# Top-2 expert layers: routing spread by DMA instead of TensorE, contraction two places later; weights loaded in turns

## Chip, cores and metric

One core of a Trainium2 chip. The metric is the device time of one execution in microseconds (us); the median of three runs of the kernel before is 5891.85 us.

## What is computed

The input x has 32 sequences of 256 tokens with 128 features (8192 tokens, 64 tiles of 128). Eight layers follow one another, each of the form x = x + f(layernorm(x)): latent attention, top-2 experts (`ffn_b`), small linear attention, the same top-2 experts again with the same weights (`ffn_d`), large linear attention, expert-choice FFN, a delta-rule mixer, expert-choice FFN. The change is in the two top-2 layers and in how all weights are loaded. The top-2 layer of the reference, with 8 experts and an inner width of 128:

```
scores = softmax(xt @ gate_w.T); top_vals, idx = top_k(scores, 2)
xs = xt[:, None, :] * weights[:, :, None]          # the token scaled by its weight
for e in range(8):
    h  = silu(xs @ w1[e].T + b1[e])
    x2 = h @ w2[e].T + b2[e]
    x3 = xs @ w3[e].T + b3[e]
    y += sum(x2 * x3 * (idx == e))
z = (silu(xt @ sw1.T) * (xt @ sw2.T)) @ sw3.T       # the shared part
return y + z
```

## The kernel before

**Layers.** `build` (L2587) keeps x and its statistics in SBUF. A stage `load` takes x in four parts from the SyncE queue (SP) and the constants and all weights from the ScalarE queue, one after the other in the order of `WEIGHTS` (letters A to G: A latent attention, B top-2, C small attention, E large attention, F the expert-choice layers, G the delta mixer). ScalarE waits for all of them (L2626) before the stage ends. Every stage ends with a barrier of all engines (L80), SP among them. Before each layer `finish_stats` (L170) turns sums into mean and 1/std.

**A top-2 layer** (`top2_ffn`, L722) first runs `gate`, which normalizes and transposes all tokens into `xT_all` and makes the logits, and `softmax8`, whose hook `top2` (L736) ranks the eight scores of each token on VectorE, keeping `picked_all` (0 or 1) and `g_all` (the weight, 0 where not picked). The main stage then walks over 16 iterations of 512 tokens (two sequences) in a loop.

**One iteration.** Features lie on partitions and tokens on columns, so a token's weight has to stand on all 128 partitions. `spread_expert` (L810) does this on TensorE: per expert four transposes of the broadcast weight into `GB` and four bf16 matmuls of the broadcast mask into `MB`. VectorE multiplies the tokens by `GB` into `xs` (`scale`, L914); ScalarE copies `MB` out (`masks`, L884). `expand_x` (L828) and `expand_h` (L837) multiply by w3 and w1 into PSUM `X` and `H` (two buffers each), ScalarE applies Silu with the bias b1 (L899), `contract` (L842) multiplies by w2, back into the buffer of `H` that Silu has read. VectorE forms t1 = (X + b3) * mask (`third`, L921), y = (H + b2) * t1 (`second`, L930) and adds y into `ysum` (L951). Two shared places of the same shape (weights sw2, sw1) come ahead of the experts; their product `hz` (L938) is contracted at the end (L865), `ysum` is added with the identity (L870), and VectorE adds the sum to x and takes its statistics (`residual`, L149).

**Order.** It is written out by hand for each engine, with counting semaphores. TensorE's order for step n is `contract(n)`, `expand_x(n + 2)`, `spread_expert(n + 1)`, `expand_h(n + 2)`; shared places are n = 0 and 1. A new iteration's first expansions come after the last one's identity matmuls.

Of the kernel before, what the change touches and what calls it, by code (L numbers as in the profile page):

```python
# [19 lines left out]
P = 128  # L20
D = 128
T = 256
# [147 lines left out]
def finish_stats(sh, name):  # L170

    nc = sh.nc
    with Stage(nc, name) as st:
# [548 lines left out]
def top2_ffn(sh, w, name):  # L722
# [5 lines left out]
    nc, NE, NS = sh.nc, 8, sh.seqs  # L728
    with ExitStack() as ctx:
# [3 lines left out]
        picked_all = keep("picked_all", [P, sh.tiles, NE])  # L733
        gate(sh, name + "_gate", w["B_gateT"], g_all, xT_all)

        def top2(st):  # L736

            half = sh.tiles // 2
            better, equal = st.sb("better", [P, half, NE, NE]), st.sb("equal", [P, half, NE, NE])
            rank = st.sb("rank", [P, half, NE])  # L740

            def run(vec, c):
                for b in range(2):
# [9 lines left out]
                    picked = picked_all[:, b * half:(b + 1) * half, :]  # L753
                    c.link(vec.tensor_scalar(picked, rank[:], 1.5, None, ALU.is_lt))
                    c.link(vec.tensor_tensor(g, g, picked, ALU.mult))
# [4 lines left out]
        N2 = 2 * T  # L760
        with Stage(nc, name) as st:
            g, picked = st.sb("g", [P, 4, NE]), st.sb("picked", [P, 4, NE], BF16)
            identb, touch = st.sb("identb", [P, P], BF16), st.sb("touch", [P, 1])
            xs, picked_f = st.sb("xs", [P, 4, N2]), st.sb("picked_f", [P, 2, N2])
            h, hz = st.sb("h", [P, 2, N2]), st.sb("hz", [P, 2, N2])
            t1, y, ysum = st.sb("t1", [P, 2, N2]), st.sb("y", [P, 2, N2]), st.sb("ysum", [P, N2])
            GB, MB, Y = (st.ps(n, 512) for n in ("g_ps", "picked_ps", "y_ps"))
            H = [st.ps("h0_ps", 512), st.ps("h1_ps", 512)]
            X = [st.ps("x0_ps", 512), st.ps("x1_ps", 512)]
            ch = st.chain()  # L770
            ready = st.semaphore("ready", 1)
            staged = st.semaphore("staged", 1)


            STEPS, SH = NE + 2, 2
            spread = st.semaphore("spread", NE, True)
            picked_sb, scaled = st.semaphore("picked_sb", NE, True), st.semaphore("scaled", NE, True)
            x_ps, h_ps = st.semaphore("x_ps", STEPS), st.semaphore("h_ps", STEPS)
            act_done = st.semaphore("act_done", STEPS, True)
            down, d_taken = st.semaphore("down", NE, True), st.semaphore("d_taken", NE, True)  # L780
            x_taken = st.semaphore("x_taken", STEPS, True)
            total = st.semaphore("total", 1)
            out_ps, out_read = st.semaphore("out_ps", 1, True), st.semaphore("out_read", 1, True)

            with nc.Block() as block:

                @block.gpsimd
                def _(pool):
                    pool.memset(touch[:], 0.0)
                    pool.tensor_copy(identb[:], sh.c("ident")).then_inc(ready.sem, 1)  # L790
                    st.give_credits(pool)
                    with pool.Fori(0, NS // 2) as i:
                        pool.wait_ge(spread.sem, spread.last(i))
                        pool.tensor_copy(g[:], g_all[:, bass.ds(4 * i, 4), :])
                        pool.tensor_copy(picked[:], picked_all[:, bass.ds(4 * i, 4), :]).then_inc(staged.sem, 1)

                @block.tensor
                def _(pe):
                    pe.wait_ge(ready.sem, 1)
                    with pe.Fori(0, NS // 2) as i:  # L800
                        xT = xT_all[:, bass.ds(i * N2, N2)]

                        def prev(sig, m, n):

                            if m > 0:
                                pe.wait_ge(sig.sem, sig.now(i, m))
                            else:
                                pe.wait_ge(sig.sem, sig.last(i, m + n))

                        def spread_expert(e):  # L810
                            prev(scaled, e, NE)
                            prev(picked_sb, e, NE)
                            for k in range(4):
                                c = slice(128 * k, 128 * k + 128)
                                pe.transpose(GB[:, c], g[:, k, e:e + 1].broadcast_to([P, P]), sh.c("ident"))
                                ins = pe.matmul(MB[:, c], picked[:, k, e:e + 1].broadcast_to([P, P]), identb[:],  # L816
                                                start=True, stop=True)
                            ins.then_inc(spread.sem, 1)

                        def source(n):  # L820
                            return xs[:, n % 4, :] if n >= SH else xT

                        def expand_x(n):
                            if n >= SH:
                                pe.wait_ge(scaled.sem, scaled.now(i, n - SH + 1))
                            prev(x_taken, n - 1, STEPS)
                            a = w["B_w3T"][:, 128 * (n - SH):128 * (n - SH) + 128] if n >= SH else w["B_sw2T"][:, 128 * n:128 * n + 128]
                            pe.matmul(X[n % 2][:], a, source(n), start=True, stop=True).then_inc(x_ps.sem, 1)  # L828

                        def expand_h(n):  # L830

                            if n in (2, 3):
                                pe.wait_ge(act_done.sem, act_done.now(i, n - 1))
                            else:
                                prev(d_taken, n - 3, STEPS)
                            a = w["B_w1T"][:, 128 * (n - SH):128 * (n - SH) + 128] if n >= SH else w["B_sw1T"][:, 128 * n:128 * n + 128]
                            pe.matmul(H[n % 2][:], a, source(n), start=True, stop=True).then_inc(h_ps.sem, 1)  # L837

                        def contract(n):
                            e = n - SH  # L840
                            pe.wait_ge(act_done.sem, act_done.now(i, n + 1))
                            pe.matmul(H[n % 2][:], w["B_w2T"][:, 128 * e:128 * e + 128], h[:, n % 2, :],  # L842
                                      start=True, stop=True).then_inc(down.sem, 1)

                        for n in range(SH):
                            expand_x(n)
                            expand_h(n)
                            if n == 0:
                                pe.wait_ge(staged.sem, staged.now(i))
                                spread_expert(0)  # L850
                        for n in range(STEPS):
                            if n >= SH:
                                contract(n)
                            if n + 2 < STEPS:
                                expand_x(n + 2)
                                if n + 1 < NE:
                                    spread_expert(n + 1)
                                expand_h(n + 2)

                        pe.wait_ge(out_read.sem, out_read.last(i))  # L860
                        pe.wait_ge(x_taken.sem, x_taken.now(i, SH))
                        for k in range(4):
                            t = slice(128 * k, 128 * k + 128)
                            for s in range(2):
                                pe.matmul(Y[:, t], hz[:, s, t], w["B_sw3T"][:, 128 * s:128 * s + 128], start=(k == 0 and s == 0), stop=False,  # L865
                                          skip_group_check=True)
                        pe.wait_ge(total.sem, total.now(i))
                        for k in range(4):
                            t = slice(128 * k, 128 * k + 128)
                            ins = pe.matmul(Y[:, t], ysum[:, t], sh.c("ident"), start=False, stop=True, skip_group_check=True)  # L870
                        ins.then_inc(out_ps.sem, 1)

                @block.scalar
                def _(act):
                    act.wait_ge(ready.sem, 1)
                    with act.Fori(0, NS // 2) as i:
                        def masks(e):
                            act.wait_ge(spread.sem, spread.now(i, e + 1))

                            if e < 2:  # L880
                                act.wait_ge(x_taken.sem, x_taken.last(i))
                            else:
                                act.wait_ge(x_taken.sem, x_taken.now(i, SH + e - 1))
# [1703 lines left out]
def build(nc, x_in, const_in, weights_in, out):  # L2587
# [3 lines left out]
    with ExitStack() as ctx:  # L2591
# [47 lines left out]
        for n, layer in enumerate(LAYERS):  # L2639
            finish_stats(sh, f"norm{n}")  # L2640
            layer(sh, w)
            if n == 3:
                until_ffn.close()
# [31 lines left out]
```

## Time and profile before

| | |
|---|---|
| median of the runs (5891.5 to 5900.9) | 5891.85 us |
| the profiled execution's own time | 5878.81 us |
| its span, first to last instruction | 5877.1 us |
| TensorE matmul busy | 5129.0 us, 87% |
| VectorE (DVE) busy | 3379.6 us, 58% |
| ScalarE (ACT) busy | 2019.4 us, 34% |
| GpSimd (POOL) busy | 542.5 us, 9% |

The profile is of one execution. PE is TensorE's matmul, PEld its weight load, DVE VectorE, ACT ScalarE; a `q` behind an engine is its sequencer. A float32 matmul is recorded as two instructions, so a line with "x2" is one matmul of the program. A row of the timeline gives start, duration, engine, line, operation, what it writes and reads, the count of merged instructions and, in brackets, the idle time before it and what ended it. Busy shares are means over stages with different limits.

### The profile page before, as it was taken

How to read it: one execution, taken by the hardware profiler on the slowest of the kernel's cores; microseconds unless marked ns; L12 is line 12 of the kernel's file. 1: busy time of each engine (PE TensorE's matmuls, PEld its weight loads, DVE VectorE, ACT ScalarE, POOL GpSimd, SP SyncE). 2: the span in 40 equal slices, each digit the busy share in tenths (PEclk: the TensorE clock that was granted, in tenths of full speed). 3: DMA queues.
4: the chain of work that ended last, by engine and by line, in shares of the span. 5: the costliest groups of instructions: out<-in, count | busy, mean ns of one | idle time of the engine just before them, and what ended most of it. 6: DMA issues, size and time to landing. Idle time of an engine off the chain costs nothing. (4 is left out here: it accounts for less than half of the span.)

```text
span 5877.1 us, 155368 instructions
## 1 busy us (share of the span) xinstructions
PE 5129.0 (87%) x62368; PEld 3462.7 (59%) x62368; DVE 3379.6 (58%) x6442; ACT 2019.4 (34%) x3732; POOL 542.5 (9%) x548
## 2 busy tenths in 40 slices
PE   5999879998969999999999997997877877766997
PEld 2555545455655555888888876775444444435776
DVE  4565566667866665555555544443566666654443
ACT  2444423335633333444444432222222222222222
POOL 2444300001210000000000000000111111110000
PEclk9999879999979999999999988998999899986999
DMA  3000000000000000000000000000000000000001
GB/s 103 0 0 0 0 0 0 0 0 1 0 0 0 0 0 0 0 0 0 0 0 0 0 0 0 0 0 17 19 19 18 15 21 19 19 15 0 0 0 29
DMA packets 38247, 43.53 MB, mean 7 GB/s; under 512 B 6736, under 2 KB 34608, under 8 KB 37552
## 3 DMA queue, kind: packets, MB, share of 16 engines
q1 hardware_dynamic: 32080, 27.90, 1.9%
q10 hardware_dynamic: 5856, 10.77, 0.6%
q8 instruction: 283, 4.64, 0.3%
q14 instruction: 28, 0.23, 0.0%
HBM read 14.96 MB, written 4.19 MB: 3 GB/s over the span
## 5 line engine op out<-in xcount | busy, mean ns | idle before, releaser
L1461 DVE SCALAR_TENSOR_TENSOR large_f<-large_qk_ps,large_e 128x512 f32<-128x512 f32 x257 | 177.8, 692 | 437.5 <-ACT large_e L1421 437.5
L1308 PE MATMUL large_o_ps<-large_v,large_A 128*128 128x65 f32 x3072 | 395.7, 279 | 4.1
L1308 PEld LDWEIGHTS large_o_ps<-large_v,large_A 128*128 128x128 f32 x3072 | 362.2, 192 | 38.2 <-issue 10.8
L496 ACT ACTIVATE latent_probs<-latent_ring 128x1024 f32<-128x1024 f32 x192 | 186.1, 1021 | 222.1 <-PE latent_ring L383 222.1
L1472 DVE TENSOR_TENSOR large_A<-large_scores,large_mask 128x768 f32<-128x768 f32 x256 | 242.9, 949 | 7.3 <-PE large_scores L1308 7.3
L581 DVE TENSOR_REDUCE latent_part<-latent_ring 128x8 f32<-128x1024 f32 x132 | 154.9, 1215 | 148.3 <-PE latent_ring L359 148.3
L1308 PE MATMUL large_scores<-large_f 64*128 64x256 f32 (+1 forms) x2048 | 238.3, 350 | 0.0
L1930 PE MATMUL delta_wide_bank<-delta_xT,delta_wtap 128*128 128x512 f32 x408 | 219.3, 672 | 15.8 <-DVE delta_outs L2320 13.0
L1308 PEld LDWEIGHTS large_scores<-large_f 64*128 64x128 f32 x2048 | 181.5, 186 | 85.9 <-issue 74.2
L1419 ACT ACTIVATE large_neg<-large_qk_ps 128x512 f32<-128x512 f32 x257 | 153.4, 597 | 217.5 <-PE large_qk_ps L1308 217.5
L1430 ACT COPY large_yT<-large_yT_ps 128x256 f32<-128x256 f32 x256 | 95.3, 372 | 357.0 <-PE large_yT_ps L1369 357.0
L1638 PE MATMUL ffn_f_h_ps<-ffn_f_xin,F_w 128*128 128x128 f32 x1024 | 150.7, 292 | 27.4 <-DVE ffn_f_selp L1721 26.6
L539 POOL TENSOR_SCALAR_AFFINE_SELECT latent_probs<-latent_probs 128x1024 f32<-128x1024 f32 x128 | 142.3, 1135 | 348.3 <-ACT latent_probs L496 346.1
L1638 PE MATMUL ffn_h_h_ps<-ffn_h_xin,F_w 128*128 128x128 f32 x1024 | 149.4, 291 | 27.4 <-DVE ffn_h_selp L1721 26.6
L1421 ACT ACTIVATE large_e<-large_neg 128x512 f32<-128x512 f32 x257 | 161.8, 630 | 8.1
L914 DVE TENSOR_TENSOR ffn_b_xs<-ffn_b_xT_all,ffn_b_g_ps 128x512 f32<-128x512 f32 x128 | 88.1, 688 | 131.1 <-PE ffn_b_picked_ps L816 131.1
L914 DVE TENSOR_TENSOR ffn_d_xs<-ffn_d_xT_all,ffn_d_g_ps 128x512 f32<-128x512 f32 x128 | 88.1, 688 | 128.9 <-PE ffn_d_picked_ps L816 128.9
L1915 POOL MEMSET delta_half<- 128x32 f32 x1 | 0.1, 124 | 1718.5 <-POOLq L80 1718.5
L1308 PE MATMUL large_qk_ps<-large_xT,large_wqp 128*128 128x256 f32 x514 | 156.6, 386 | 1.6 <-DVE large_f L1461 1.2
L405 PEld LDWEIGHTS latent_out_ps<-latent_probs,latent_v_pad 128*32 128x32 f32 x3072 | 95.8, 109 | 102.4 <-POOL latent_probs L539 76.1
L884 ACT COPY ffn_b_picked_f<-ffn_b_picked_ps 128x512 f32<-128x512 f32 x128 | 74.9, 585 | 235.5 <-DVE ffn_b_t L921 215.9
L884 ACT COPY ffn_d_picked_f<-ffn_d_picked_ps 128x512 f32<-128x512 f32 x128 | 74.9, 585 | 233.5 <-DVE ffn_d_t L921 215.9
(487 smaller groups left out, 12323.9 us busy)
## 6 DMA issues: line engine op xcount, KB each, us to landing
delta_prod<-delta_v_f SPq DMA_DIRECT2D x272, 70.0 KB
F_w<-F_w_dram ACTq DMA_DIRECT2D x2, 2048.0 KB, 20.0
out_dram<-x SPq DMA_DIRECT2D x1, 4096.0 KB, 15.9
consts<-const_dram ACTq DMA_DIRECT2D x1, 514.5 KB, 3.5
B_w1T<-B_w1T_dram ACTq DMA_DIRECT2D x1, 512.0 KB, 8.4
B_w3T<-B_w3T_dram ACTq DMA_DIRECT2D x1, 512.0 KB, 10.0
B_w2T<-B_w2T_dram ACTq DMA_DIRECT2D x1, 512.0 KB, 11.8
E_wqT<-E_wqT_dram ACTq DMA_DIRECT2D x1, 512.0 KB, 13.4
```

Of the source, the lines that this page charges most:

```text
L496: act.activation(probs[u][:, 8 * p:8 * p + 8, :], pair(T_SLOT[u][p]), ACT.Exp, scale=SCALE).then_inc(expd.sem, 1)
L539: pool.affine_select(at, at, [[0, 8], [1, P]], ALU.is_ge, 0.0, base=0, channel_multiplier=-1).then_inc(masked.sem, 1)
L581: ins = vec.tensor_reduce(out, pair(S_SLOT[u][p]).rearrange("p (j r) t -> p j r t", r=4), AX.X, ALU.max)
L884: act.copy(picked_f[:, e % 2, :], MB[:]).then_inc(picked_sb.sem, 1)
L914: vec.tensor_tensor(xs[:, (e + SH) % 4, :], xT, GB[:], ALU.mult).then_inc(scaled.sem, 1)
L1308: return pe.matmul(out, lhsT, rhs, start=start, stop=stop, **k)
L1419: act.activation(neg[:, p % 2, :], QK[:], ACT.Relu, scale=-1.0).then_inc(neg_ready.sem, 1)
L1421: act.activation(e[:, p % 2, :], neg[:, p % 2, :], ACT.Exp, scale=-1.0).then_inc(elu_in.sem, 1)
L1461: vec.scalar_tensor_tensor(f[:, p % 2, :], QK[:], 0.0, e[:, p % 2, :], ALU.max, ALU.add).then_inc(f_ready.sem, 1)
L1472: vec.tensor_tensor(A[:, p % 2].rearrange("p a (b t) -> p a b t", b=3), S[:, 1024 * (p % 2):1024 * (p % 2) + 1024].rearrange("p (a b t) -> ...
L1638: ins = pe.matmul(H[e % 2][:, P * m:P * m + P], w["F_w1"][:, w0:w0 + P], xin[:, :, e, :], start=True, stop=True)
L1930: return pe.matmul(out, lhsT, rhs, start=start, stop=stop, skip_group_check=True)
```

## The change

In the top-2 layers the hook `top2` forms a signed weight, g + picked - 1: the weight where picked, about -1 where not. The main stage transposes it four times on TensorE, copies it to SBUF and stores it to a DRAM tensor; then SP loads for each iteration a [128, 8, 512] tile `gB` with every partition getting the same 16 KB, into two buffers in turn; the load for n waits for the last mask of n - 2. VectorE's `scale` is max(gB, 0) * x; ScalarE adds b3 to X into `t1` (`third`), and a new VectorE operation `mask` multiplies t1 by (gB >= 0). `spread_expert`, `masks` and GpSimd's copies go. The contraction has its own buffers `Z`, and `contract(e)` comes behind the expansion of expert e + 2; the shared contraction comes before the last expert's, and the next iteration's shared expansions before the identity matmuls. The loop body holds two iterations; the last two are written out behind it.

Weights: `load` takes only x, the constants and A. B, C, E and G are issued by SP in the stage `norm0` and waited for in `norm1`. F shares its memory with A, B and C; it is issued in `norm4` and waited for in `norm5`. `front` on VectorE is scale 0, scale 1 and the two shared products of the next iteration. The diff, cut to its core:

```diff
@@ finish_stats
+            if on_sync:
+                block.sync(on_sync)
@@ top2_ffn, top2 (NB = 4, TL = 16)
+                    for n in range(NB // 2):
+                        t = slice(n * TL, n * TL + TL)
+                        ins = vec.scalar_tensor_tensor(signed[:, b * (NB // 2) + n].rearrange("p e t -> p t e"), picked[:, t, :], -1.0, g[:, t, :], ALU.add, ALU.add)
+                    c.link(ins)
@@ top2_ffn, main stage
+            def ago(eng, sig, n, m):
+                eng.wait_ge(sig.sem, sig.now(n, m) if m > 0 else sig.last(n, m + sig.per))
...
+                def _(sync):
+                    sync.wait_ge(gT_sb.sem, 1)
+                    sync.dma_start(route.rearrange("n e (t s) -> (e t) n s", s=P), gT[:]).then_inc(stored.sem, 16)
+                    sync.wait_ge(stored.sem, 16)
+                    for n in range(NI):
+                        if n >= 2:
+                            sync.wait_ge(masked.sem, masked.now(n - 2))
+                        t = 4 * n
+                        src = route[t // TL, :, t % TL * P:t % TL * P + N2]
+                        sync.dma_start(gB[n % 2][:], src.unsqueeze(0).broadcast_to([P, NE, N2])).then_inc(gB_in[n % 2].sem, 16)
@@ TensorE (k = 0 and 1 are shared, k = e + 2)
+                    def expand(n, k):
+                        source = tokens(n)
+                        if k >= SH:
+                            pe.wait_ge(scaled.sem, scaled.now(n, k - SH + 1))
+                            source = xs[:, (k - SH) % 4, :]
+                        if 2 <= k < 4:
+                            pe.wait_ge(hz_done.sem, hz_done.now(n, k - 1))
+                        else:
+                            ago(pe, t1_done, n, k - 3 if k >= 4 else k - 1)
+                        pe.matmul(X[k % 2][:], weight(k, "B_sw2T", "B_w3T"), source, start=True, stop=True).then_inc(x_ps.sem, 1)
+                        ago(pe, act_done, n, k - 1)
+                        pe.matmul(H[k % 2][:], weight(k, "B_sw1T", "B_w1T"), source, start=True, stop=True).then_inc(h_ps.sem, 1)
+                    def contract(n, e):
+                        pe.wait_ge(act_done.sem, act_done.now(n, e + SH + 1))
+                        ago(pe, d_taken, n, e - 1)
+                        pe.matmul(Z[e % 2][:], w["B_w2T"][:, P * e:P * e + P], h[:, e % 2, :], start=True, stop=True).then_inc(down.sem, 1)
...
+                    def one(i, s, last=False):
+                        n = 2 * i + s
+                        expand(n, 2)
+                        expand(n, 3)
+                        for e in range(NE):
+                            if e + 4 < STEPS:
+                                expand(n, e + 4)
+                            if e == NE - 1:
+                                add_shared(n)
+                            contract(n, e)
+                        if not last:
+                            expand(n + 1, 0)
+                            expand(n + 1, 1)
+                        add_experts(n)
@@ ScalarE (its one() has third(e), gate_of(e) for e in 0..7)
+                    def third(n, e):
+                        k = e + SH
+                        act.wait_ge(x_ps.sem, x_ps.now(n, k + 1))
+                        ago(act, d_taken, n, e - 2)
+                        act.activation(t1[:, e % 4, :], X[k % 2][:], ACT.Identity, bias=w["B_b3T"][:, e:e + 1]).then_inc(t1_done.sem, 1)
@@ VectorE
+                    def scale(i, s, e):
+                        n = 2 * i + s
+                        if e == 0:
+                            vec.wait_ge(gB_in[s].sem, gB_in[s].now(i))
+                        ago(vec, h_ps, n, e - 1 if e >= 4 else e - 3)
+                        vec.scalar_tensor_tensor(xs[:, e % 4, :], gB[s][:, e, :], 0.0, tokens(n), ALU.max, ALU.mult).then_inc(scaled.sem, 1)
+                    def mask(n, s, e):
+                        vec.wait_ge(t1_done.sem, t1_done.now(n, e + 1))
+                        vec.scalar_tensor_tensor(t1[:, e % 4, :], gB[s][:, e, :], 0.0, t1[:, e % 4, :], ALU.is_ge, ALU.mult).then_inc(masked.sem, 1)
@@ VectorE's order (second and the sum as before)
+                    def one(i, s, last=False):
+                        for e in range(2, 4):
+                            scale(i, s, e)
+                        mask(n, s, 0)
+                        for e in range(NE):
+                            if e + 1 < NE:
+                                mask(n, s, e + 1)
+                            second(n, e)
+                            if e + 4 < NE:
+                                scale(i, s, e + 4)
...
+                        if not last:
+                            front(i + s, 1 - s)
+                        vec.wait_ge(out_ps.sem, out_ps.now(n))
@@ build
+        second = [k for k in weights_in if k[0] in "BCEG"]
+            finish_stats(sh, f"norm{n}", {0: fetch_second, 1: wait_second, 4: fetch_late, 5: wait_late}.get(n))
```

## Rows read from the trace of the kernel before

**Rows 1.** Busy time by stretch: five iterations; the second layer's main stage; the load stage
```profile
core 0: us, PE busy (x) PEld busy (x) DVE busy (x) ACT busy (x) POOL busy (x), PEclk, DMA share, GB/s
1004.50:1179.80 175.30, 168.78 (x722) 87.77 (x721) 118.15 (x195) 61.36 (x101) 1.81 (x10) 1.00 0.00 0
1741.00:2306.00 565.00, 540.90 (x2304) 281.95 (x2304) 378.12 (x624) 196.38 (x320) 6.15 (x34) 1.00 0.00 0
0.00:48.70 48.70, 0.00 (x0) 0.00 (x0) 13.71 (x67) 0.04 (x1) 0.20 (x4) 1.00 0.96 307
```
**Rows 2.** Timeline of VectorE: first scale of the layer and of later iterations; successive operations
```profile
793.77 0.69 DVE L914 TENSOR_TENSOR ffn_b_xs<-ffn_b_xT_all,ffn_b_g_ps 128x512 f32<-128x512 f32 x1 [6.83 <-PE ffn_b_picked_ps L816]
794.38 0.68 DVE L938 TENSOR_TENSOR ffn_b_hz<-ffn_b_h,ffn_b_x_ps 128x512 f32<-128x512 f32 x1
...
818.81 0.75 DVE L930 SCALAR_TENSOR_TENSOR ffn_b_y<-ffn_b_h_ps,B_b2T,ffn_b_t 128x512 f32<-128x512 f32 x1
819.47 0.74 DVE L921 SCALAR_TENSOR_TENSOR ffn_b_t<-ffn_b_x_ps,B_b3T,ffn_b_picked_f 128x512 f32<-128x512 f32 x1
...
829.21 0.69 DVE L914 TENSOR_TENSOR ffn_b_xs<-ffn_b_xT_all,ffn_b_g_ps 128x512 f32<-128x512 f32 x1 [0.60 <-PE ffn_b_picked_ps L816]
...
1004.53 0.69 DVE L914 TENSOR_TENSOR ffn_b_xs<-ffn_b_xT_all,ffn_b_g_ps 128x512 f32<-128x512 f32 x1 [0.57 <-PE ffn_b_picked_ps L816]
```
**Rows 3.** Timeline of TensorE over one expert's step in an iteration
```profile
1011.59 1.02 PE L842 MATMUL ffn_b_h_ps<-ffn_b_h,B_w2T 128*128 128x512 f32 x2
1012.44 1.02 PE L828 MATMUL ffn_b_x_ps<-ffn_b_xs,B_w3T 128*128 128x512 f32 x2
1013.30 0.27 PE L815 MATMUL ffn_b_g_ps<-consts,ffn_b_g 128*128 128x128 f32 x1
...
1013.97 1.08 PE L837 MATMUL ffn_b_h_ps<-ffn_b_xs,B_w1T 128*128 128x512 f32 x2
1014.88 0.59 PE L842 MATMUL ffn_b_h_ps<-ffn_b_h,B_w2T 128*128 128x512 f32 x1
```
**Rows 4.** Timeline of the last iteration's end: shared contraction, identity matmuls, residual
```profile
1348.46 1.75 PEld L865 LDWEIGHTS ffn_b_y_ps<-B_sw3T,ffn_b_hz 128*128 128x128 f32 x15 [0.24 <-issue]
...
1351.15 0.97 PEld L870 LDWEIGHTS ffn_b_y_ps<-consts,ffn_b_ysum 128*128 128x128 f32 x8 [0.94 <-DVE ffn_b_ysum L951]
...
1352.49 0.42 DVE L153 TENSOR_TENSOR x<-x,ffn_b_y_ps 128x256 f32 x1 [1.39 <-PE ffn_b_y_ps L870]
...
1354.06 0.52 DVE L156 BATCH_NORM_STATS2 stats<-x  x2
```
**Rows 5.** Groups by line in the delta mixer, xcount | busy, mean ns | idle before
```profile
L2302 DVE SCALAR_TENSOR_TENSOR delta_nkq<-delta_kT,delta_betaB 128x512 f32<-128x512 f32 x17 | 11.8, 693 | 0.6
L2197 ACT ACTIVATE delta_vbT<-delta_wide_bank,G_rb2c 128x512 f32<-128x512 f32 x16 | 11.0, 687 | 57.8 <-PE delta_wide_bank L1930 57.8
```
**Rows 6.** Timeline of the main stage's start in the first top-2 layer
```profile
786.51 0.43 DVE L755 TENSOR_TENSOR ffn_b_g_all<-ffn_b_g_all,ffn_b_picked_all 128x256 f32<-128x256 f32 x1
788.38 1.28 ACT L887 ACT_TABLE_LOAD   x1 [28.05 <-POOL ffn_b_identb L790]
788.56 2.07 PE L828 MATMUL ffn_b_x_ps<-ffn_b_xT_all,B_sw2T 128*128 x2 [31.90 <-POOLq L73]
790.42 1.92 PE L837 MATMUL ffn_b_h_ps<-ffn_b_xT_all,B_sw1T 128*128 x2
```
**Rows 7.** DMA issues: count, KB each, median us from issue to landing
```profile
out_dram<-x SPq DMA_DIRECT2D x1, 4096.0 KB, 15.9
consts<-const_dram ACTq DMA_DIRECT2D x1, 514.5 KB, 3.5
```
**Rows 8.** Timeline of the load stage: first and last of the second group's issues, statistics, `norm0`, latent attention
```profile
4.18 0.45 ACTq L2625 DMA_DIRECT2D B_gateT<-B_gateT_dram  x1
...
24.56 3.19 DVE L2636 BATCH_NORM_STATS2 stats<-x 128x6 f32<-128x128 f32 x16 [1.38 <-DMA x<-x_dram]
...
42.56 0.45 ACTq L2625 DMA_DIRECT2D G_wo<-G_wo_dram  x1
...
48.66 1.28 ACT L198 ACT_TABLE_LOAD   x1 [48.66 <-PEq L80]
...
51.76 0.50 PEld L281 LDWEIGHTS latent_front_ps<-A_wuqT,A_wdq 32*128 32x128 f32 x2 [51.76 <-issue]
```
**Rows 9.** SP's waits: line waited for, us in total, times, longest us
```profile
SPq L80 <- PEq L80: 25.2, 28, 4.5
```

More of the change, by code:

```diff
@@ L722, in top2_ffn @@
 def top2_ffn(sh, w, name):
-    nc, NE, NS = sh.nc, 8, sh.seqs
+    nc, NE, NS, SH = sh.nc, 8, sh.seqs, 2
+    NI, N2, STEPS = NS // 2, 2 * T, NE + 2
+    half = sh.tiles // 2
+    TL = min(16, half)
+    NB, rows = sh.tiles // TL, NE * TL
     with ExitStack() as ctx:
@@ new lines, in top2_ffn @@
+            touch, gT = st.sb("touch", [P, 1]), st.sb("gT", [rows, NB, P])
+            gB = [st.sb(f"gB{s}", [P, NE, N2]) for s in range(2)]
+            xs, t1 = st.sb("xs", [P, 4, N2]), st.sb("t1", [P, 4, N2])
+            hz, h, ysum = st.sb("hz", [P, SH, N2]), st.sb("h", [P, 2, N2]), st.sb("ysum", [P, N2])
+            Y = st.ps("y_ps", 512)
+            X, H, Z = ([st.ps(f"{n}{j}_ps", 512) for j in range(2)] for n in "xhz")
+            ch = st.chain()
+            ready, gT_ps, gT_sb = (st.semaphore(n, 1) for n in ("ready", "gT_ps", "gT_sb"))
@@ new lines, in top2_ffn, with iterations @@
+            out_ps, out_read = st.semaphore("out_ps", 1), st.semaphore("out_read", 1, True)
+            def ago(eng, sig, n, m):
+                eng.wait_ge(sig.sem, sig.now(n, m) if m > 0 else sig.last(n, m + sig.per))
+            def iterations(eng, one):
+                if NI > 2:
+                    with eng.Fori(0, NI // 2 - 1) as i:
+                        for s in range(2):
+                            one(i, s)
+                one(NI // 2 - 1, 0)
+                one(NI // 2 - 1, 1, True)
@@ L787, in _ @@
                 @block.gpsimd
                 def _(pool):
-                    pool.memset(touch[:], 0.0)
-                    pool.tensor_copy(identb[:], sh.c("ident")).then_inc(ready.sem, 1)
+                    pool.memset(touch[:], 0.0).then_inc(ready.sem, 1)
                     st.give_credits(pool)
[L792 to L795, printed above, removed]
@@ L797, in _ @@
                 @block.tensor
                 def _(pe):
[L799 to L861, printed above, removed]
-                        for k in range(4):
[L863 to L867, printed above, removed]
@@ L903, in _ @@
+                    act.wait_ge(ready.sem, 1)
+                    act.activation(touch[:], touch[:], ACT.Silu)
+                    act.wait_ge(gT_ps.sem, 1)
+                    act.copy(gT[:].rearrange("r n t -> r (n t)"), Y[0:rows, 0:NB * P]).then_inc(gT_sb.sem, 1)
+                    for k in range(SH):
+                        shared_gate(0, k)
+                    iterations(act, one)
                 @block.vector
@@ L941, in _, with front, one @@
+                    def front(i, s):
+                        for e in range(2):
+                            scale(i, s, e)
+                        for k in range(SH):
+                            shared(2 * i + s, k)
+                    def one(i, s, last=False):
+                        n = 2 * i + s
+                        c.restart()
+                        for e in range(2, 4):
+                            scale(i, s, e)
+                        mask(n, s, 0)
                         for e in range(NE):
-                            second(e)
```

192 lines of the change are left out of this document (92 added, 100 removed).

## The prediction

> **What bounds the kernel now.** I read busy time by stretch first. In the main stage of a top-2 layer TensorE is busy 96% (168.78 of 175.30 us), at a granted clock of 1.00 (the 2.4 GHz level), VectorE 67%, ScalarE 35%; the second layer's stage looks the same; and the load stage has no TensorE work at all for 48.7 us while DMA moves 307 GB/s [rows 1]. Then the timeline of VectorE: an iteration begins with the first `scale`, and between 829.21 and 1004.53 lie five of them, so the period is 175.32 / 5 = 35.06 us [rows 2]. Then TensorE over one expert: contract to expand_x 0.85, expand_x to spread 0.86, spread to expand_h 0.67, expand_h to contract 0.91 [rows 3]. The reader should see one matmul right behind the other: 3.29 us per expert with no gap, 0.67 of it the routing spread. Waits are at the iteration's ends only: the identity matmuls came 0.94 us late behind the last sum [rows 4].
>
> TensorE's own work per iteration: 28 large matmuls (4 shared, 24 of experts) at 0.855 = 23.94; the shared contraction, 16 halves at 1.75 / 15 = 0.117, = 1.87; the identity, 0.97; the spread 8 x 0.67 = 5.36 [rows 3, 4]. Sum 32.14, so 2.92 us of the 35.06 are waits.
>
> **The loop after the change.** The spread goes: 26.78 us are left, and the question is whether anything makes TensorE wait.
>
> VectorE: start to start, an operation with two tensors takes 0.61 and one with a per-partition scalar 0.66 [rows 2]; the `scale` and `mask` of the change have both tensors in SBUF and last 0.69 where the trace has that form [rows 5], so I take 0.61. Per iteration 16 x 0.61 (scale, mask) + 8 x 0.66 (second) + 7 x 0.61 (sum) + 2 x 0.61 (shared) + 2.09 (residual, 1352.49 to 1354.58 [rows 4]) = 9.76 + 5.28 + 4.27 + 1.22 + 2.09 = 22.6. In the four steps that have all four operations it is 2.49 against TensorE's 3 x 0.855 = 2.57: just enough. ScalarE: 16 operations of 0.69 and two of 0.6 are 12.2: no bound. GpSimd's copies, 1.81 us in five iterations [rows 1], lay beside other work: 0. Identity with a bias is an ordinary 0.69 there, in a loop that uses other functions too, and has no table load of its own line [rows 5], while a load shows as a row of 1.28 [rows 6].
>
> The tightest place is behind the residual. Counted from the end of the last expansion of an iteration: contract 5 and 6, shared contraction and contract 7 end at 0.86 + 0.86 + 1.87 + 0.86 = 4.45; the next iteration's four shared matmuls end at 7.87, and hide the last `second` and sum (ready near 6.3), whose wait goes; the identity ends at 8.84. VectorE has done both scales and both shared products by 9.5 (the second Silu ends near 8.7), then the residual, so `scale(2)` ends near 12.2. TensorE does expansions 2 and 3 until 12.26. So expansion 4 waits for nothing or some tenths. Contract(e) comes a full step (2.57) after the expansion it needs, against a drain of 0.28, 0.69 of Silu and a semaphore: covered, where before Silu had only the spread beside it. If that cover were gone it would cost about 0.7 per expert. I take 27.0 for the period: 26.78 and 0.2.
>
> SP: 16 loads of 2 MB per layer. The load for n is issued after the last mask of n - 2, one period and some 3 us, so 30 us, ahead of its first `scale`. What waits behind SP's wait is only the next load. The price of such a load isn't in the trace: the output's 4 MB land 15.9 us after issue, and the constants' 0.5 MB in 3.5 [rows 7]. Half of the first and a little, 9 us, is my value (the row nearest in size); the ends are 7, from 307 GB/s without any latency [rows 1], and 24, as long as all of x took beside the weights [rows 8]. All lie under 30.
>
> By the Trainium skill (DMA: Bandwidth & Descriptors, Anatomy of one DMA) a transfer is a fixed 2 us plus its bytes at 436 GB/s; an estimate by it is 6.8 us, the start below would come 2.2 us earlier per layer and the sum would be 4 us lower. The output's row is slower than that, and I keep the row.
>
> **Start and end of a layer.** Four small operations for the signed weight, about 0.28 each, 1.1. Before, top-2 ended at 786.94 and ScalarE's table load began at 788.38 [rows 6]; now 789.5; with table load and touch 791.0 (the four transposes are done by then); copy 0.6; store of 256 KB about 4 (between 3.5 [rows 7] and 8); load 9: first `scale` near 804.6, against 793.77 [rows 2]. Behind it two scales and a shared product, 1.9, until expansion 2. TensorE has then stood still for some 7 us; the first matmuls after a long idle took 1.86 instead of 0.86 (788.56 to 790.42 [rows 6], the 1.2 GHz level), so I add 3.0 for three of them (ends 0 and 3). Then 15 periods of 27.0 = 405; the last iteration without the next one's expansions, 24 x 0.855 + 1.87 = 22.4; its tail (drain 0.28, second 0.75, sum 0.75, identity and drain 1.25, residual 2.09) 5.1. End: 804.6 + 1.9 + 3.0 + 405 + 22.4 + 5.1 = 1242.0, against 1354.06 + 0.52 = 1354.58 [rows 4]: 112.6 us less. Two layers: 225.
>
> **Head.** The load stage ends when x and its statistics are there. x took until 24.56 beside the weights [rows 8]; alone 4 MB take about 16 [rows 7], with constants 18; statistics 3.2 and the barrier 1: `norm0` near 22.5 instead of 48.66. But SP then issues 34 loads inside `norm0`, and SP takes part in the barrier that ends it (28 waits at L80 [rows 9]). 34 x 0.45 = 15.3 us at the least [rows 8]; the 5.9 MB at 307 GB/s are 19, and the queue pushed back before (4.18 to 43.0 for 37 issues). I take 18: latent attention starts near 41.3 instead of 51.76, a gain of 10. Ends: 26 (SP delays nobody) and -8 (as slow as before, 37). F is issued in `norm4` while its statistics run, 3 issues; the waits in `norm1` and `norm5` come hundreds of us after the issue: 0 for both, and if F were late it would cost its 2 x 2 MB, some 17 us.
>
> **Sum.** 225 + 10 = 235 us. From the profiled execution's own 5878.81: 5643.8. The median of the runs is 13.0 higher, and my forecast is for it: 5891.85 - 235 = 5657.
>
> **Rivals.** (1) VectorE becomes the bound. If an operation starts only when the last has ended, a full step is 2 x 0.69 + 0.75 + 0.68 = 2.81 [rows 2, 5], 0.24 over TensorE's, and with a semaphore's 0.1 between second and sum nearly 0.4 in four steps; the period is 28.5, and 30 periods (15 in each layer) add 45: 5702. For it: the margin of 0.08 per step. Against it: the operation at 819.47 began before the one of 818.81 ended, at 819.56 [rows 2]. The Trainium skill (VectorE: DVE Perf Modes, The DRAIN you can't avoid) says the next operation does not start before the pipeline has emptied, though one that is not held starts earlier; the trace here agrees with the second half. Chance 18%.
>
> (2) The broadcast load doesn't keep up, and the kernel is slower than before. Every partition reads the same 16 KB of DRAM, and no row shows such a read. Its price is the load's own time L: over about 30 us the period becomes L, minus what double buffering hides; from L = 27.0 + 235 / 30 = 34.8 on, 60 GB/s, it decides against the change. At 40 us: 5657 + 30 x 13 = 6047. Against it: 307 GB/s from many queued loads [rows 1]. Chance 4%.
>
> (3) Loading during compute does nothing, since SP's issues hold `norm0` as long as ScalarE's held `load`: gain 0 to -8, 5667 to 5675. Chance 12%. (4) The opposite: SP delays nobody, or the first broadcast is quick: 5657 - 16 = 5641. Chance 10%. (5) Identity and Silu don't share a table: two loads of 1.28 per expert, 8 x (2 x 0.69 + 2 x 1.28) + 1.2 = 32.7 per period: 5657 + 30 x 5.7 = 5828. The row against it is that of L2197 [rows 5]. Chance 1%.
>
> **Numbers.** The forecast has 55%: 5657, 5640 to 5685 by its own ends. Range 5620 to 5730: it holds the forecast, (1), (3) and (4). A difference under 0.2%, 12 us, is about what a measurement can't tell from none. Faster: all but (2) and a small rest, 95%; same 1%; slower 4%.
>
> **What the profile would show.** Right: no L815 and L816 groups, about 27 us between the first scales of successive iterations, contraction rows ahead of which TensorE has no idle, the first `scale` some 17 us behind top-2's end, latent attention near 41. Wrong: `xs` or `t1` as releaser of TensorE's waits (1), a DMA as releaser of `scale` inside the loop (2), TensorE's clock under 1.00 in the loop, table loads in the loop (5).

## The result, and the profile after

The kernel after takes 5586.82 us in the median (5580.35 to 5593.91), the one before beside it 5894.46: a ratio of 0.9477, with the interval 0.9461 to 0.9493. It is 307 us faster where 235 were forecast, and lies below the range (5620 to 5730). The profiled executions took 5878.81 and 5580.35 us. The layers, cut at the first VectorE operation of each normalisation:

| part | before | after | difference | forecast |
|---|---|---|---|---|
| load, `norm0`, latent attention | 708.85 | 699.29 | -9.6 | -10 |
| top-2, first | 647.36 | 537.83 | -109.5 | -112.6 |
| small attention | 305.91 | 306.41 | +0.5 | not named |
| top-2, second | 645.03 | 536.80 | -108.2 | -112.6 |
| large attention | 1167.83 | 1167.90 | +0.1 | not named |
| expert choice, first | 552.21 | 549.86 | -2.4 | 0 (F's load) |
| **delta mixer** | **1281.47** | **1210.05** | **-71.4** | not named |
| expert choice, second | 551.73 | 553.86 | +2.1 | not named |

The three forecast parts gave 227.3 of the 235 us. The rest, and nearly the whole miss, came out of a layer whose code the change does not touch. The differences are those of two profiled executions and add up to 298 us, not to the 307 of the medians: the profiled execution of before, 5878.81 us, was quicker than each of the timed runs of that kernel (5888.05 to 5916.71), so its 1281.47 us in the mixer may well be at the low end.

**The top-2 loop.** Busy time by stretch, 15.5 iterations of the kernel after (columns as in [rows 1]):

```profile
802.00:1220.00 418.00, 416.27 (x1229) 205.21 (x1230) 355.47 (x599) 189.71 (x281) 0.00 (x0) 1.00 0.35 73
```

TensorE is busy 99.6% of the time at a granted clock of 1.00, where it was 96% [rows 1]; VectorE has gone from 67% to 85%. VectorE's timeline, the first two `scale` of three successive iterations, against [rows 2]:

```profile
799.96 1.29 DVE L932 SCALAR_TENSOR_TENSOR ffn_b_xs<-ffn_b_gB,ffn_b_xT_all 128x512 f32<-128x512 f32 x2 [21.46 <-DMA ffn_b_gB<-ffn_b_route]
...
827.66 1.28 DVE L932 SCALAR_TENSOR_TENSOR ffn_b_xs<-ffn_b_gB,ffn_b_xT_all 128x512 f32<-128x512 f32 x2
...
854.38 1.28 DVE L932 SCALAR_TENSOR_TENSOR ffn_b_xs<-ffn_b_gB,ffn_b_xT_all 128x512 f32<-128x512 f32 x2
```

The periods here are 27.70 and 26.72; from 827.66 on they alternate between about 26.7 and 27.3, up to 962.36, and 962.36 - 799.96 over six is 27.07 us. TensorE over one expert's step, against [rows 3]:

```profile
1002.65 1.02 PE L847 MATMUL ffn_b_z_ps<-ffn_b_h,weights_in_turn 128*128 128x512 f32 x2
...
1003.51 1.02 PE L840 MATMUL ffn_b_x_ps<-ffn_b_xs,weights_in_turn 128*128 128x512 f32 x2
...
1004.37 1.02 PE L842 MATMUL ffn_b_h_ps<-ffn_b_xs,weights_in_turn 128*128 128x512 f32 x2
...
1005.23 1.02 PE L847 MATMUL ffn_b_z_ps<-ffn_b_h,weights_in_turn 128*128 128x512 f32 x2
```

Contract, `expand_x`, `expand_h`, contract: 2.58 us, no idle in brackets, and no spread. The largest wait inside the loop that has a name is for `scale`, at the beginning of expansion 4. It is one of the weight loads, 11.1 us in 15 iterations; of it the matmuls themselves stood idle for 1.7 us:

```profile
PEld ffn_b_x_ps L840 <- DVE ffn_b_xs L932: 11.1, 15, 1.1
...
PE ffn_b_x_ps L840 <- DVE ffn_b_xs L932: 1.7, 6, 0.3
```

**The broadcast.** DMA issues of the kernel after (KB each, median us to landing), against [rows 7]:

```profile
ffn_b_gB<-ffn_b_route SPq DMA_DIRECT2D x16, 2048.0 KB, 15.6
...
ffn_b_route<-ffn_b_gT SPq DMA_DIRECT2D x1, 256.0 KB, 2.3
```

A load of 2 MB takes 15.6 us, not the 9 taken; a store 2.3, not 4. Inside the loop the load has some 30 us, and nothing waits for it.

**The head.** `norm0`'s first operation, SP's last weight load, the first work of latent attention, against [rows 8]:

```profile
23.78 0.27 DVE L186 TENSOR_TENSOR mean<-stats 128x64 f32<-128x64 f32 x1 [0.91 <-PEq L80]
...
40.45 0.79 SPq L2643 DMA_DIRECT2D G_wo<-G_wo_dram  x1
...
42.10 0.50 PEld L284 LDWEIGHTS latent_front_ps<-weights_in_turn 32*128 32x128 f32 x2 [42.10 <-issue]
```

`norm0` begins at 23.78 (forecast 22.5), SP issues until 41.24 (17.5 us; forecast 18), latent attention starts at 42.10 (forecast 41.3).

**The delta mixer.** Busy time in this layer, before, then after:

```profile
4027.20:5308.67 1281.47, 979.35 (x32114) 539.27 (x32114) 757.76 (x1142) 314.62 (x588) 156.72 (x54) 0.89 0.08 19
```

```profile
3798.09:5008.14 1210.05, 950.16 (x32114) 527.09 (x32114) 754.56 (x1141) 314.07 (x588) 156.77 (x54) 0.91 0.08 20
```

TensorE's waits there in its bank of small matmuls that have no releaser (us in total, times, longest), before, then after:

```profile
PE delta_chain_bank L1930 <- issue: 136.3, 99, 2.9
```

```profile
PE delta_chain_bank L1953 <- issue: 83.4, 87, 2.6
```

That is 53 us fewer of "issue" (waits for nothing that the profile shows), and 29 us less busy time for as many matmuls, at a granted clock of 0.91 instead of 0.89; some other waits grew.

### The profile page after: what moved, and what is told of

Same layout as the page of the kernel before. It is cut to its first block and busy times, and to the rows that moved or that the text cites. A ratio compares the mean times of both kernels' runs of the same rounds, so it can differ in the third digit from the quotient of the medians.

```text
span 5578.6 us, 150206 instructions
## 1 busy us (share of the span) xinstructions
PE 4886.1 (88%) x60328; PEld 3317.5 (59%) x60328; DVE 3363.8 (60%) x6450; ACT 2020.5 (36%) x3674; POOL 530.3 (10%) x482
## 5 line engine op out<-in xcount | busy, mean ns | idle before, releaser
L1661 PE MATMUL ffn_h_h_ps<-ffn_h_xin,weights_in_turn 128*128 128x128 f32 x1024 | 153.8, 296 | 27.4 <-DVE ffn_h_selp L1744 26.6
L1661 PE MATMUL ffn_f_h_ps<-ffn_f_xin,weights_in_turn 128*128 128x128 f32 x1024 | 149.2, 290 | 27.4 <-DVE ffn_f_selp L1744 26.6
L1661 PEld LDWEIGHTS ffn_h_h_ps<-ffn_h_xin,weights_in_turn 128*128 128x128 f32 x1024 | 132.7, 202 | 41.5 <-issue 31.8
L1760 DVE COPY ffn_h_selT<-ffn_h_selT_ps 128x256 f32<-128x256 f32 x128 | 54.3, 425 | 167.0 <-PE ffn_h_selT_ps L1667 161.7
L1331 PE MATMUL large_qk_ps<-large_xT,large_wkp 128*128 128x256 f32 x514 | 153.3, 380 | 0.0
L1760 DVE COPY ffn_f_selT<-ffn_f_selT_ps 128x256 f32<-128x256 f32 x128 | 54.3, 425 | 162.7 <-PE ffn_f_selT_ps L1667 156.2
## 6 DMA issues: line engine op xcount, KB each, us to landing
ffn_b_gB<-ffn_b_route SPq DMA_DIRECT2D x16, 2048.0 KB, 15.6
weights_in_turn<-F_w_dram SPq DMA_DIRECT2D x2, 2048.0 KB, 10.3
out_dram<-x SPq DMA_DIRECT2D x1, 4096.0 KB, 15.9
```

Of the source, the lines that this page charges most:

```text
L1331: return pe.matmul(out, lhsT, rhs, start=start, stop=stop, **k)
L1661: ins = pe.matmul(H[e % 2][:, P * m:P * m + P], w["F_w1"][:, w0:w0 + P], xin[:, :, e, :], start=True, stop=True)
L1760: vec.tensor_copy(selT[:, e % 3, :], TR[:, 0:T]).then_inc(turned_sb.sem, 1)
```

## Experiments

### Why an untouched layer became faster

Two queues of the trace fetch instructions, q8 and q14; q14 has 6 packets in the mixer. The row of q8 in the mixer, and in the large attention, which is nearly as long, in the kernel before:

```profile
q8 instruction: 263, 4.31, 1.3%
...
q8 instruction: 2, 0.03, 0.0%
```

That is 263 packets of 16.4 KB in the mixer, two in the large attention. The profile does not say whose packets they are, but the count fits TensorE: it has 65134 recorded instructions in the mixer, 254 blocks of 256, and the stops below lie 256 apart. The mixer's loop on TensorE has 8119 recorded instructions, 31.7 blocks for each of seven passes; the loop of the large attention has 541 and is not fetched anew on each pass. The mixer's code is bursts of 32x32 matmuls, 128 recorded matmuls with 128 weight loads, just one block, with a few wide matmuls between them. TensorE's timeline over part of a pass, before:

```profile
4450.85 1.29 PE L1930 MATMUL delta_chain_bank<-delta_V,delta_N 32*32 32x32 f32 x128
4452.07 1.98 PE L1930 MATMUL delta_wide_bank<-delta_xT,delta_wtap 128*128 128x512 f32 x4
4453.98 1.00 PE L1930 MATMUL delta_chain_bank<-delta_Q,delta_Vt 32*32 32x32 f32 x94
4455.30 0.50 PE L1930 MATMUL delta_chain_bank<-delta_Q,delta_Vt 32*32 32x32 f32 x34 [0.31 <-issue]
4455.73 1.99 PE L1930 MATMUL delta_wide_bank<-delta_xT,delta_wtap 128*128 128x512 f32 x4
4457.64 0.95 PE L1930 MATMUL delta_chain_bank<-delta_V,delta_N 32*32 32x32 f32 x89
4461.05 0.54 PE L1930 MATMUL delta_chain_bank<-delta_V,delta_N 32*32 32x32 f32 x39 [2.45 <-issue]
4461.52 1.13 PE L1930 MATMUL delta_wide_bank<-delta_xT,G_wbr 128*128 128x512 f32 x2
4462.57 0.94 PE L1930 MATMUL delta_chain_bank<-delta_Q,delta_Vt 32*32 32x32 f32 x86
4465.80 0.57 PE L1930 MATMUL delta_chain_bank<-delta_Q,delta_Vt 32*32 32x32 f32 x42 [2.29 <-issue]
```

The same part of a pass, after:

```profile
4197.77 1.29 PE L1953 MATMUL delta_chain_bank<-delta_V,delta_N 32*32 32x32 f32 x128
4198.99 1.98 PE L1953 MATMUL delta_wide_bank<-delta_xT,delta_wtap 128*128 128x512 f32 x4
4200.90 0.57 PE L1953 MATMUL delta_chain_bank<-delta_Q,delta_Vt 32*32 32x32 f32 x43
4201.87 0.92 PE L1953 MATMUL delta_chain_bank<-delta_Q,delta_Vt 32*32 32x32 f32 x85 [0.40 <-issue]
4202.72 1.99 PE L1953 MATMUL delta_wide_bank<-delta_xT,delta_wtap 128*128 128x512 f32 x4
4204.64 0.54 PE L1953 MATMUL delta_chain_bank<-delta_V,delta_N 32*32 32x32 f32 x38
4205.59 0.97 PE L1953 MATMUL delta_chain_bank<-delta_V,delta_N 32*32 32x32 f32 x90 [0.42 <-issue]
4206.49 1.13 PE L1953 MATMUL delta_wide_bank<-delta_xT,G_wbr 128*128 128x512 f32 x2
4207.55 0.50 PE L1953 MATMUL delta_chain_bank<-delta_Q,delta_Vt 32*32 32x32 f32 x35
4209.14 0.99 PE L1953 MATMUL delta_chain_bank<-delta_Q,delta_Vt 32*32 32x32 f32 x93 [1.09 <-issue]
```

Each burst of 128 is cut in two by a stop without a releaser, or not at all: before at 94, 89 and 86, for 0.31, 2.45 and 2.29 us, after at 43, 38 and 35, for 0.40, 0.42 and 1.09. From burst to burst the cut drifts by the instructions of the wide matmuls between. The long stops inside a burst end 1.2 to 1.6 us behind the landing of a 16 KB packet. Counted from the loop's branch, the cuts lie 256 instructions apart, and with the place of the loop in the program they give one grid (why its sum is about 115 and not 0 is not shown):

| kernel | loop starts at, modulo 256 | cuts at, from the loop's start, modulo 256 | sum, modulo 256 |
|---|---|---|---|
| before | 123 | 246 to 247 | 113 to 114 |
| after | 227 | 144 to 145 | 115 to 116 |
| e2 (below) | 227 | 142 to 143 | 113 to 114 |
| e3 (below) | 123 | 248 to 249 | 115 to 116 |

In all sixteen traces, every gap of over 0.35 us between the starts of two neighbouring instructions of such a burst lies at one place modulo 256, that of its kernel: 72 such gaps before, 61 after, 91 in e7.

The top-2 layers of the change have more TensorE code, and push the mixer's loop from instruction 13179 of the program to 14051 (the traces record some 870 more instructions ahead of it). **Theory 1:** the place of the code against the blocks made the 71 us. **Theory 2:** the place of the tiles and weights in SBUF, or the time of the loads, did. Two kernels move one without the other, a third undoes the gain.

**e1, loads only.** `finish_stats`' `on_sync` and the changed part of `build`, with the old `top2_ffn`.

> The kernel before with the weights' part of the change alone: F takes the place of A, B and C, each group of weights is fetched during compute, the old top-2 layers stay. Theory 1 (the delta mixer gained 71 us because TensorE's instruction stream stands elsewhere against the 16 KB blocks in which it is fetched; this edit moves the start of the mixer's loop by 4 instructions only, 127 past a multiple of 256 instead of 123): the mixer stays within 8 us of the 1281.5 us it takes before. Theory 2 (it gained because its tiles or weights lie elsewhere in SBUF, or were loaded at another time): it falls to about 1210 us. Head: 10 us less than before, as in the kernel after. Top-2 layers unchanged. So 5892 - 10 = about 5882 us by theory 1, 5811 us by theory 2.

**e2, 26 idle matmuls in the kernel before.**

```diff
+                for _ in range(26):
+                    mm(Y[0][0:32, 0:32], ident[0:32, 0:32], ident[0:32, 0:32])
                 for n in range(3):
                     for tau in range(TAPS):
                         ins = pe.transpose(Y[n][:, col(tau)], ...
```

> The kernel before with 26 idle 32x32 matmuls (104 TensorE instructions, under 2 us) ahead of the delta mixer's loop, so that the loop starts 227 instructions past a multiple of 256 as in the kernel after; nothing else is touched. Theory 1 (place of the code against the fetched blocks): the mixer falls from 1281.5 to 1210 us (within 8), the run from 5892 to about 5821 us. Theory 2 (place of the tiles in SBUF, time of the loads): the mixer stays at 1281 to 1284 us and the run at 5892 to 5895 us.

**e3, 38 idle matmuls in the kernel after,** at the same lines.

> The kernel after with 38 idle 32x32 matmuls (152 TensorE instructions, under 3 us) ahead of the delta mixer's loop, so that the loop starts 123 instructions past a multiple of 256 as in the kernel before. Theory 1: the mixer goes back from 1210 to 1281 us (within 8), the run from 5587 to about 5658 us, which is what the prediction's sum gave. Theory 2: 1210 to 1213 us and 5587 to 5590 us.

Measured, mixer and whole run: e1 1303.1 and 5894.4 us (ratio 0.9987, 0.9974 to 0.9999); e2 1216.3 and 5819.0 (0.9870, 0.9846 to 0.9894); e3 1295.1 and 5670.2 (0.9619, 0.9599 to 0.9639). The same wait as above, in e1, e2 and e3:

```profile
PE delta_chain_bank L1933 <- issue: 155.5, 119, 2.6
```

```profile
PE delta_chain_bank L1930 <- issue: 83.6, 89, 2.6
```

```profile
PE delta_chain_bank L1953 <- issue: 144.7, 114, 2.9
```

Theory 2 falls: with the new layout and loads alone the mixer gained nothing, it took 22 us more at a place 4 instructions further on. Theory 1 holds both ways: idle work made the kernel before 81 us faster, and took 83 us from the kernel after. Its bound of 8 us around the one profile of before was too narrow (e1 +22, e3 +14).

**e6 to e9, e13, e14: other places.** The kernel after with 16, 28, 50 and 64 idle matmuls, then unchanged and with 64 again.

> The kernel after with 16 idle 32x32 matmuls (64 TensorE instructions) ahead of the delta mixer's loop: the loop starts 35 past a multiple of 256. If the place against the fetched blocks decides and its effect is smooth, the mixer lies between the two known places, about 1245 us (1210 at 227, 1281 to 1303 at 123 and 127), the run near 5622 us. If it jumps with which burst of small matmuls the edge of a block falls in, anything from 1190 to 1310 us. If place does not matter, 1210 us.

> The kernel after with 28 idle 32x32 matmuls (112 instructions) ahead of the loop: 83 past a multiple of 256, 40 short of the place of the kernel before. Smooth: 1265 to 1300 us in the mixer, the run at 5642 to 5677 us. Jumping: 1190 to 1310 us. No matter: 1210 us.

> The kernel after with 50 idle 32x32 matmuls (200 instructions) ahead of the loop: 171 past a multiple of 256, half way between the place of before (123) and of after (227). Smooth: about 1245 us in the mixer, the run near 5622 us. Jumping: 1190 to 1310 us. No matter: 1210 us.

> The kernel after with 64 idle 32x32 matmuls (256 TensorE instructions, one whole 16 KB block) ahead of the delta mixer's loop, whose start so stands at 227 again. If only the place modulo 256 matters, the mixer takes 1210 to 1220 us, as after and as the kernel before with 26 idle matmuls, though 50 of them gave 1251 us, 16 gave 1313 us and 28 gave 1362 us. If the idle matmuls themselves, or the distance the code was moved, cost the time, it takes more than 1300 us.

> The kernel after, unchanged, on the same chip as the next run: a second profile of its mixer with the loop at 227. If the five profiles at 227 so far (1210.1, 1216.3, 1214.4, 1213.7 and 1222.8 us) show the spread from execution to execution, the mixer lies at 1205 to 1225 us and the run at 5575 to 5600 us.

> The kernel after with 64 idle matmuls again, whose one profile had 1236.3 us in the mixer and 5608.5 us in all. If only the place modulo 256 matters and that execution was at the slow end of the spread, the median is 0 to 8 us above that of the unchanged kernel (the idle matmuls themselves take about 3 us). If a whole block of distance costs something of its own, it stays 20 us or more above.

All profiles, one execution each, by the place of the loop (e10 to e12 stand below):

```
place   delta mixer, us
 35     1313.3 (e6)
 83     1362.0 (e7)
123     1281.5 (before)  1295.1 (e3)
127     1303.1 (e1)
171     1251.1 (e8)
203     1223.6 (e11)
227     1210.1 (after)  1217.2 (e13)  1216.3 (e2)  1214.4 (e4)  1213.7 (e5)
        1222.8 (e10)  1221.0 (e14)  1236.3 (e9)
243     1213.1 (e12)
```

The wait in e7, the slowest, and busy time over its mixer:

```profile
PE delta_chain_bank L1953 <- issue: 175.9, 122, 2.8
```

```profile
3800.00:5160.00 1360.00, 1004.83 (x32169) 550.88 (x32170) 759.79 (x1145) 314.69 (x589) 156.97 (x54) 0.88 0.07 18
```

Between 83 and 227 lie 152 us, half of what the whole change brought. e8 came as the smooth curve says; e6 and e7 missed it by 68 and 62 us, since the slowest place measured is 83 and not 123. e9 came out at 1236, 16 us over what was expected, and left open whether a whole block of distance costs something of its own. Repeated, it has a median of 5595.3 us against 5588.6 of the unchanged kernel on the same chip: 6.7 us, within the 8 expected, so the place modulo 256 is nearly all. One place gave 1210 to 1236 us in eight executions; what makes that spread, and why the stops are longer at one place than at another, stays open.

### The parts of the change

**e4, contraction one place behind.**

```diff
                         expand(n, 2)
-                        expand(n, 3)
                         for e in range(NE):
-                            if e + 4 < STEPS:
-                                expand(n, e + 4)
+                            if e + 3 < STEPS:
+                                expand(n, e + 3)
```

> The kernel after with each contraction one expansion behind instead of two; as many TensorE instructions as after. If the loop of the top-2 layers is held by TensorE's own work (26.8 us an iteration) and the gate's 0.69 us on ScalarE fits behind the next expansion's 1.7 us, the period stays 27.0 us (within 0.4) and the run at 5587 us (within 13). If the new place is what removed the waits, each of the 8 contractions waits for its gate again, 0.69 + 0.17 us each, 6.9 us an iteration, and the two layers grow by 110 us each, to about 5807 us.

5582.5 us (0.9464, 0.9448 to 0.9480). The period is 26.71 us, from 829.02 to 962.59 in five, and steady: TensorE's work alone. The layers are 3.4 us shorter each (534.42, 533.36).

```profile
802.00:1220.00 418.00, 417.41 (x1234) 207.21 (x1235) 360.66 (x606) 190.78 (x282) 0.00 (x0) 0.99 0.31 74
```

The second place was not needed: the gate's 0.69 us lies behind the two matmuls of one expansion, 1.7 us. It brought the alternating wait for `scale` instead; here the weight loads keep 6.6 us of it, in 27 waits of 0.3 at most, and the matmuls none. The rival's 110 us fall. One place behind is also where the kernel before had its contraction: by its order and by [rows 3], an expansion of the next place lies between the `expand_h` of an expert and its contraction. So the "two places" of the change are one more than before, and this part gains nothing.

**e5, the first broadcast in four pieces.**

```diff
+                        if n == 0:
+                            for e in range(0, NE - 2, 2):
+                                sync.dma_start(gB[0][:, e:e + 2, :], src[e:e + 2].unsqueeze(0).broadcast_to([P, 2, N2])).then_inc(piece[e // 2].sem, 16)
+                            sync.dma_start(gB[0][:, NE - 2:NE, :], ...).then_inc(gB_in[0].sem, 16)
...
+                        if s == 0 and e in (0, 2, 4):
+                            vec.wait_ge(piece[e // 2].sem, 16)
```

> The kernel after with the first broadcast load of each top-2 layer cut into four of two experts each, every one with its own semaphore; all other loads whole, as many TensorE instructions as after. In the kernel after the first load takes 16.2 us from its issue at 783.79 to the first scale at 799.96. Theory A (a load's time goes with its bytes, four quarters follow one another at about 4 us each, and TensorE needs 5.1 us for two experts): the first scale comes 10 to 12 us earlier and the later pieces are in time, so each top-2 layer falls from 537 to about 526 us and the run by about 22 us, to 5565. Theory B (a load has a fixed cost near 10 us whatever its size): the first scale comes less than 4 us earlier, or the later pieces are late by as much, and the run stays within 8 us of 5587.

5567.4 us (0.9442, 0.9422 to 0.9461). VectorE's first operations of the main stage:

```profile
790.01 1.29 DVE L940 SCALAR_TENSOR_TENSOR ffn_b_xs<-ffn_b_gB,ffn_b_xT_all 128x512 f32<-128x512 f32 x2 [11.06 <-DMA ffn_b_gB<-ffn_b_route]
...
793.88 1.29 DVE L940 SCALAR_TENSOR_TENSOR ffn_b_xs<-ffn_b_gB,ffn_b_xT_all 128x512 f32<-128x512 f32 x2 [1.38 <-DMA ffn_b_gB<-ffn_b_route]
```

The first `scale` comes at 790.01 instead of 799.96, the next piece is there 3.87 us later: theory A. The layers fell by 10.1 and 8.4 us.

**e10, SP's loads issued in the latent layer.** The block of `latent_attention` gets `block.sync(fetch_second)`, `norm0` loses it.

> The kernel after with SP's 34 weight loads issued in the latent layer's block instead of in the first normalisation's, whose end waits for SP's last issue at 41.24 us. If that wait is all that holds the latent layer's start, its first matmul comes 15 to 17 us earlier (42.10 to about 26 us) and the run falls from 5587 to about 5571 us. If the loads themselves (8.5 MB on SP's queue) hold the latent layer, or its own first operations wait for something else, under 4 us are gained.

5573.6 us (0.9435, 0.9418 to 0.9453). SP's first issue and TensorE's first matmul:

```profile
26.90 0.36 SPq L2644 DMA_DIRECT2D weights_in_turn<-B_gateT_dram  x1
...
26.95 1.75 PE L285 MATMUL latent_front_ps<-weights_in_turn 32*128 32x128 f32 x6 [26.95 <-PEq L80]
```

26.95 instead of 42.10: 15.2 us, as expected; from `norm0` on the layer is 14.0 us shorter. SP's 34 issues run beside it; 1.2 of the 15.2 us are lost again in the layer. (The loads are the 5.9 MB of the prediction, not the 8.5 MB expected here.)

**e11, e12: all together, at two places.** e4, e5 and e10 in one kernel, with 58 and 4 idle matmuls.

> The kernel after with the first broadcast load cut into four, each contraction one expansion behind, SP's loads issued in the latent layer's block, and 58 idle matmuls that put the mixer's loop at 203 (after: 227). The three edits outside the mixer: 18.5 + 4 to 7 + 16 us, so 5587 - 40 = 5547 us with the mixer at 1210. The place 203 lies between 171 (1251 us) and 227 (1210 us): if the time falls on towards 227, 1225 to 1235 us in the mixer and 5565 us in all; if the lowest place lies between, under 1210 us and under 5547 us.

> The same kernel with 4 idle matmuls: the mixer's loop at 243. Between 227 (1210 us) and 291, that is 35 of the next block (1313 us): if the time rises evenly, 1236 us in the mixer and 5573 us in all; if the lowest place lies behind 227, under 1210 us and under 5547 us.

e11 5556.6 us (0.9415, 0.9393 to 0.9437), e12 5547.8 (0.9395, 0.9379 to 0.9412), faster than the kernel after (0.9461 to 0.9493). The mixer's 1223.6 lies just under the 1225 to 1235 expected; 1213.1 at 243 lies between the two cases, and inside the spread of 227, so no slope shows from 227 to 243. The rest of e12: latent attention -14.3, top-2 -13.6 and -12.9 us against the kernel after, about the sum of its parts.

## Why the prediction was wrong

**The step that failed is the sum.** "225 + 10 = 235 us" takes every layer that the diff does not name as unchanged, without a word on what keeps it so. The mixer gave 71.4 us more, through the place of its code. Nor did the range have such a term: by the table, places alone can move this kernel from -71 to +81 us around the 1281.5 of before. With the mixer's loop back at 123, in e3, the kernel after takes 5670.2 us, inside the range and 13 over the forecast. A part that is costed at nothing needs a reason for it; here the row of the instruction queue would have been the one to read: 263 packets in the mixer beside two in the large attention, and 136.3 us of "issue" among TensorE's waits.

**The loop: right.** TensorE is the bound, and the period is 27.0 to 27.1 us (forecast 27.0). VectorE does 355.5 us in 15.5 iterations, 22.9 each (22.6), and keeps up: rival 1 falls. Its sign, `xs` as a releaser of TensorE's waits, does appear, but at expansion 4 alone, where the prediction had TensorE wait "for nothing or some tenths"; the weight loads wait 0.7 us there on average. The reason given for the contraction was misread: "before Silu had only the spread beside it" does not fit the order of the kernel before, and with one place behind the cover is there as well (e4).

**Start of a layer: two terms mis-sized.** The load was 16.2 us from issue to the first `scale` instead of 9, inside the ends of 7 and 24; the store 2.3 instead of 4. The first matmuls after the long idle cost 1.8 instead of 3.0: two took 1.87 and 1.61 instead of 0.855. The first `scale` came 21.5 us behind VectorE's last routing operation, not some 17, and layers came out 3.1 and 4.4 us short of the forecast. By the Trainium skill (DMA: Bandwidth & Descriptors, Anatomy of one DMA), whose fit is for DMAs issued by GpSimd, the load would take an estimated 6.8 us; this load is SP's, and the trace disagrees. The row that the prediction kept was too quick also: it wrote 4 MB once, where this read repeats 16 KB for every partition. That the repeating is the reason is not shown. Rival 2 falls, since 15.6 us lie well within 30.

**The head: right, term by term,** -9.6 for -10. Rivals 3 and 4 stood on either side; e10, with SP out of the way, gains 14.0 of rival 4's 16 us. **F: right.** Its two large loads take 10.3 us each beside a layer of 1168 us. **Rival 5 falls:** there is no table load in the loop.

## What to carry to other kernels

Where a loop is fetched anew on each pass (8119 TensorE instructions here), any edit ahead of it that changes TensorE's number of instructions shifts its code against the fetched blocks: look for the instruction queue's packets and for waits on "issue", put that layer's swing into the range, and try a few idle instructions before the loop. Compare layers, not totals, before laying a gain to the edit: here a quarter of it was somewhere else. A barrier waits for every engine, so an engine that only issues loads belongs in a block that is long anyway.

## What was not expected of the hardware

- Instruction fetch shows on TensorE: stops of up to 2.9 us, 136.3 us in 99 stops in the mixer of the kernel before, 175.9 in that of e7. The Trainium skill (Runtime: NRT & Kernel Launch, Instruction fetch mechanics) has blocks of 16 KiB and 256 instructions, which the trace bears out, and calls the crossing from one to the next "mostly hidden". Of some 254 crossings in this layer most are, but the 99 stops take 11% of its time, and the measurement decides.
- TensorE's busy time goes with the stops: the same matmuls took 950 us after at a granted clock of 0.91, 979 before at 0.89, and 1005 in e7 at 0.88.
- A broadcast read from DRAM moves 2 MB in 15.6 us, 134 GB/s, where the output's 4 MB took 15.9 [rows 7]; pieces of 512 KB follow one another at 3.9 us, the same rate. In the kernel after, F's two plain loads of 2 MB, issued within 1 us of each other, landed after 10.3 us (median), so it is not the size alone.
